# Another order of the stages on the five engines of a three-layer transformer kernel

**Trace summary.** How to read it: one execution, slowest core, us unless ns; L and a number is a source line. 1 busy time by engine, 2 the same in 40 slices (tenths; PEclk the granted TensorE clock), 3 DMA queues, 4 the chain that set the end, 5 groups by cost and what they waited for, 6 DMA issues and landing times.

```text
span 256.4 us, 6292 instructions; the slowest of 8 cores (251.4 to 256.4 us)
## 1 busy us (share of the span) xinstructions
PE 229.4 (89%) x1977; PEld 174.5 (68%) x1977; DVE 201.2 (78%) x661; ACT 158.7 (62%) x559; POOL 113.8 (44%) x165
## 2 busy tenths in 40 slices
...
GB/s 80 223 128 134 133 168 236 95 17 88 135 213 114 167 173 81 215 167 246 229 201 173 184 165 205 125 124 127 139 109 0 3 4 41 3 0 0 4 3 42
DMA packets 37296, 30.08 MB, mean 117 GB/s; under 512 B 2960, under 2 KB 35984, under 8 KB 37136
## 3 DMA queue, kind: packets, MB, share of 16 engines
...
## 4 chain that ended last, share of the span: by engine, by line
PE 69%; ACT 9%; DMA 8%; issue 5%; DVE 4%; POOL 3%; SPq 1%; DVEq 0%; ACTq 0%
PE bank L793 16%; PE bank L814 15%; PE bank L620 6%; PE bank L720 5%; PE bank L711 5%; ACT probs L898 4%; PE bank L731 3%; PE bank L649 3%; DMA cross_weights<-in_cross_weights 3%; PE bank L694 3%; PE bank L746 3%; PE bank L683 2%; DMA keys_lo<-qk_parts 2%; DMA ctx_squares<-in_values 2%; DVE qk_parts L1070 1%
## 5 line engine op out<-in xcount | busy, mean ns | idle before, releaser
L1162 DVE SCALAR_TENSOR_TENSOR t<-bank,gate,t 128x256 f32<-128x256 f32 x124 | 51.8, 475 | 2.1 <-PE bank L814 2.1
L956 ACT ACTIVATE ctxT<-bank 128x512 f16<-128x512 f32 x32 | 19.1, 597 | 49.0 <-PE bank L793 32.4
L814 PE MATMUL bank<-vals_hi,ctxT 128*128 128x256 f16 x256 | 48.1, 273 | 0.1
L900 ACT ACTIVATE probs<-bank,neg_max 128x128 f32<-128x128 f32 x96 | 33.7, 367 | 3.4 <-DVE neg_max L1085 2.8
L814 PE MATMUL bank<-vals_lo,ctxT 128*128 128x256 f16 x128 | 34.9, 273 | 0.0
L1149 DVE SCALAR_TENSOR_TENSOR ctxT<-bank,ctxT 128x512 f16<-128x512 f32 x32 | 22.0, 688 | 10.2 <-ACT ctxT L956 9.9
L814 PEld LDWEIGHTS bank<-vals_hi,ctxT 128*128 128x128 f16 x256 | 25.1, 98 | 5.2 <-issue 2.1
L720 PE MATMUL bank<-shape_constants,probs 128*128 128x128 f32 x160 | 24.8, 278 | 1.7 <-ACT probs L898 1.4
L898 ACT ACTIVATE probs<-rel_shifted,neg_max 128x128 f32<-128x128 f32 x64 | 24.7, 395 | 0.0
L793 PE MATMUL bank<-x2T_hi,keys_hi 128*128 128x256 f16 x128 | 24.5, 273 | 0.0
L793 PE MATMUL bank<-x2T_lo,keys_hi 128*128 128x256 f16 x128 | 24.4, 273 | 0.0
(11 more groups left out here) (152 smaller groups left out, 537.4 us busy)
## 6 DMA issues: line engine op xcount, KB each, us to landing
...
```

What stands on the lines that cost most here:

```text
L814: ins = nc.tensor.matmul(banks[bank][:, t * D:(t + 1) * D], hT[q % 2][hp][:, j * width + t * P:j * width + (t + 1) * P], vals[vp][:, e, :] ...
L900: ins = nc.scalar.activation(pr[:, k % 2, i, :], banks[score_bank(k)][:, i * S:(i + 1) * S], ACT.Exp, bias=nmax[:, k % 2, i:i + 1], accum_ ...
L956: nc.scalar.activation(hT[q % 2][0], banks[hidden_bank(q)][:], ACT.Relu).then_inc(h_hi, 1)
L1162: nc.vector.scalar_tensor_tensor(acc[:, b], part, own, acc[:, b], ALU.mult, ALU.add).then_inc(y_added, 1)
```

**Starting point.**

- time, median of 3 runs: 256.19 us (255.58, 256.19, 256.67)
- the profiled execution: its time: 258.18 us
- its span on the slowest core: 256.4 us (the cores: 251.4 to 256.4)
- busy: TensorE (PE): 229.4 us, 89%
- busy: VectorE (DVE): 201.2 us, 78%
- busy: ScalarE (ACT): 158.7 us, 62%
- busy: GpSimd (POOL): 113.8 us, 44%
- chain that ended last: PE 69%, ACT 9%, DMA 8%, issue 5%, DVE 4%, POOL 3%
- DMA: 30.08 MB, mean 117 GB/s

**Task.**

```python
def reference(x, ctx_1024, g_xattn, g_ffn, ...):      # x, ctx: (32, 128, 256) float32
    # cross attention: 16 heads of 16, keys and values from the context
    x = x + jnp.tanh(g_xattn[0]) * _L0_xattn_ref(_layernorm(x), ctx_1024, Wq, bq, Wkv, bkv, Wo, bo)
    # ragged attention: 8 heads of 32; slice e of 4 uses the first 256 / 2**e channels
    x = x + jnp.tanh(g_ffn[0]) * _L0_ffn_ref(_layernorm(x), ...)
    # decayed running sum of ctx * ctx over the tokens (r = 0.9 * r + kv), times the normalized x
    x = x + jnp.tanh(g_xattn[1]) * _L1_xattn_ref(_layernorm(x), ctx_1024, ctx_1024)
    # attention with relative positions, then 32 experts with the 4 best gates per token
    x = x + jnp.tanh(g_ffn[1]) * _L1_ffn_ref(_layernorm(x), ...)
    return x

def _L1_ffn_ref(src, ...):
    ...
            att = jax.nn.softmax((ac + bd) * scale, axis=-1)
            attn_out = jnp.einsum('bhij,bjhd->bihd', att, v).reshape(Bs, Ss, Ds) @ wo
            src = src + attn_out
            x2 = _layernorm(src, ln2_g, ln2_b)
            sel = jax.nn.sigmoid(x2 @ sel_w)
            scores, idx = jax.lax.top_k(sel, K)
            gate = (jax.nn.one_hot(idx, E, dtype=sel.dtype) * scores[..., None]).sum(-2)
            h = jax.nn.relu(jnp.einsum('bsd,edh->bseh', x2, keys))
            moe_out = jnp.einsum('bseh,ehd,bse->bsd', h, values, gate)
            return src + moe_out
```

**Modification.** The five lists in `ORDER` are replaced by others. They hold the same stages, with the same instructions, sizes and semaphores; only their sequence on SyncE, GpSimd, TensorE, ScalarE and VectorE differs. The diff, cut to the beginning and to the stretch of steps 5 to 9 (the expert part differs in small swaps of neighbours; its end is nearly as before):

```diff
--- before.py
+++ after.py
@@ -141,85 +141,85 @@
...
 ORDER = dict(
     sp="""
-        place:0.0 fetch:0.0 place:0.1 fetch:1.0 place:1.0 stage:0.0 place:1.1 stage:1.0 place:2.0 fetch:2.0 place:2.1 fetch:3.0 place:3.0 fetch:4.0 place:3.1
-        stage:2.0 place:4.0 stage:3.0,4.0 place:5.0 fetch:5.0 stage:5.0,6.0,7.0 place:6.0 pos_store:0.0 pos_load:0.0 place:7.0 stage:8.0,9.0 rel_store:8.0,8.1
+        place:0.0 fetch:0.0 place:0.1 fetch:1.0 place:1.0 stage:0.0 place:1.1 stage:1.0 place:2.0 fetch:2.0 place:2.1 stage:2.0 fetch:3.0 place:3.0,3.1
+        fetch:4.0 place:4.0 fetch:5.0 stage:3.0 place:5.0 stage:4.0,5.0,6.0,7.0 place:6.0 pos_store:0.0 pos_load:0.0 place:7.0 stage:8.0,9.0 rel_store:8.0,8.1
         rel_load:8.0 rel_store:8.2 rel_load:8.1 rel_store:8.3 rel_load:8.2 rel_store:9.0 rel_load:8.3 rel_store:9.1 rel_load:9.0 rel_store:9.2 rel_load:9.1
...
     pool="""
-        clear:0.0 rstd:0.0,1.0,2.0 clear:1.0 rstd:3.0 bias:0.0 selectors:0.0 square:0.0 clear:2.0 scale:0.0 split_low:0.0 square:1.0 scale:0.1 split_low:0.1
...
+        rstd:0.0,1.0,2.0,3.0 clear:0.0 bias:0.0,1.0 clear:1.0,2.0 square:0.0 scale:0.0,0.1 square:1.0 selectors:0.0 scale:1.0,1.1 split_low:0.0 bias:2.0
...
     pe="""
-        input_T:0.0 qk:0.0 input_T:1.0 qk:1.0 input_T:2.0 scores:0.0 qk:2.0 scores:0.1 transpose:0.0 scores:0.2 v:0.0 transpose:0.1 scores:0.3 input_T:3.0
...
-        out:2.0 decayed:3.0 qk:5.0 scores:4.0 transpose:3.2 scores:4.1 inverse_T:3.0 transpose:3.3 values:3.0,3.1 v:4.0 values:3.2 transpose:4.0 input_T:6.0
-        values:3.3 transpose:4.1 scores:5.0 out:3.0 scores:5.1 qk:6.0 inverse_T:4.0 transpose:5.0 values:4.0,4.1 out:4.0 positions:0.0 v:5.0 input_T:7.0
-        transpose:5.1 qk:7.0 scores:6.0 values:5.0 inverse_T:5.0 values:5.1 scores:6.1 input_T:8.0 v:6.0 out:5.0 qk:8.0 transpose:6.0 scores:7.0 stack:8.0,8.1
-        scores:7.1 rel:8.0 stack:8.2 rel:8.1 stack:8.3 rel:8.2 v:7.0 inverse_T:6.0 transpose:6.1 rel:8.3 v:8.0 rel:8.4 transpose:7.0 input_T:9.0 rel:8.5
-        scores:8.0 values:6.0 qk:9.0 transpose:7.1 rel:8.6 inverse_T:7.0 scores:8.1 rel:8.7 stack:9.0 values:6.1 stack:9.1 rel:9.0 values:7.0 out:6.0 rel:9.1
-        scores:8.2 values:7.1 stack:9.2 rel:9.2,9.3 out:7.0 transpose:8.0 rel:9.4 scores:8.3 v:9.0 rel:9.5,9.6 stack:9.3 transpose:8.1 rel:9.7 scores:9.0
...
+        input_T:0.0 qk:0.0 input_T:1.0 qk:1.0 input_T:2.0 scores:0.0 qk:2.0 scores:0.1 input_T:3.0 transpose:0.0 scores:0.2 v:0.0 scores:0.3 transpose:0.1
...
+        decayed:2.0 transpose:2.3,3.0 inverse_T:2.0 values:2.1 scores:3.2 v:3.0 input_T:5.0 values:2.2,2.3 scores:3.3 transpose:3.1 out:2.0 scores:4.0 qk:5.0
+        decayed:3.0 inverse_T:3.0 transpose:3.2 values:3.0 transpose:3.3 values:3.1 scores:4.1 v:4.0 transpose:4.0 values:3.2,3.3 input_T:6.0 transpose:4.1
+        scores:5.0 out:3.0 values:4.0 scores:5.1 inverse_T:4.0 qk:6.0 values:4.1 transpose:5.0 out:4.0 positions:0.0 v:5.0 input_T:7.0 transpose:5.1
+        values:5.0 qk:7.0 scores:6.0 values:5.1 inverse_T:5.0 scores:6.1 input_T:8.0 v:6.0 out:5.0 qk:8.0 transpose:6.0 scores:7.0 stack:8.0,8.1 rel:8.0
+        stack:8.2 rel:8.1 stack:8.3 rel:8.2 v:7.0 transpose:6.1 inverse_T:6.0 rel:8.3 v:8.0 rel:8.4 transpose:7.0 input_T:9.0 rel:8.5 scores:7.1,8.0 rel:8.6
+        qk:9.0 values:6.0 rel:8.7 values:6.1 inverse_T:7.0 transpose:7.1 stack:9.0,9.1 scores:8.1 rel:9.0 values:7.0 out:6.0 stack:9.2 rel:9.1 values:7.1
+        scores:8.2 transpose:8.0 rel:9.2,9.3 scores:8.3 out:7.0 rel:9.4 v:9.0 transpose:8.1 rel:9.5,9.6 values:8.0 scores:9.0 transpose:8.2 values:8.1 rel:9.7
...
     act="""
-        input_copy:0.0 high:0.0 input_copy:1.0 high:1.0 input_copy:2.0 tanh:0.0 exp:0.0 high:2.0 exp:0.1,0.2 input_copy:3.0 exp:0.3 copy_pT:0.1 split_high:0.0
...
-        copy_pT:4.0 inverse_copy:4.0 split_high:3.1 high:6.0 copy_pT:5.0 split_high:4.0 exp:5.1 pos_high:0.0 input_copy:7.0 split_high:4.1 high:7.0
-        split_high:5.0 inverse_copy:5.0 exp:6.0 input_copy:8.0 exp:6.1 split_high:5.1 high:8.0 copy_pT:6.0 stack_copy:8.0,8.1 rel_copy:8.0 stack_copy:8.2
-        rel_copy:8.1 stack_copy:8.3 rel_copy:8.2 exp:7.0 rel_copy:8.3 inverse_copy:6.0 rel_copy:8.4 input_copy:9.0 rel_copy:8.5 exp:7.1 split_high:6.0
-        high:9.0 rel_copy:8.6 inverse_copy:7.0 rel_copy:8.7 copy_pT:7.0 stack_copy:9.0,9.1 rel_copy:9.0 exp:8.0 rel_copy:9.1 split_high:6.1 rel_copy:9.2
-        exp:8.1 rel_copy:9.3 stack_copy:9.2 rel_copy:9.4 copy_pT:8.0 split_high:7.0 rel_copy:9.5 exp:8.2 rel_copy:9.6 split_high:7.1 exp:8.3 rel_copy:9.7
-        stack_copy:9.3 exp:9.0 split_high:8.0 inverse_copy:8.0 exp:9.1 split_high:8.1 copy_pT:9.0 input_copy:10.0 split_high:9.0 exp:9.2,9.3 high:10.0
-        inverse_copy:9.0 split_high:9.1 expert_copy:8.0 stack_copy:10.0 rel_copy:10.0 stack_copy:10.1 rel_copy:10.1 router_exp:8.0 stack_copy:10.2
-        rel_copy:10.2 expert_copy:9.0 stack_copy:10.3 rel_copy:10.3 input_copy:11.0 router_exp:9.0 hid_high:0.0 rel_copy:10.4 split_high:10.0 rel_copy:10.5
...
+        input_copy:0.0 high:0.0 input_copy:1.0 high:1.0 input_copy:2.0 tanh:0.0 exp:0.0 high:2.0 exp:0.1 input_copy:3.0 exp:0.2 copy_pT:0.1 exp:0.3,1.0
...
+        split_high:3.0,3.1 inverse_copy:4.0 exp:5.0 high:6.0 decayed_copy:3.0 split_high:4.0 copy_pT:5.0 exp:5.1 pos_high:0.0 input_copy:7.0 split_high:4.1
+        high:7.0 split_high:5.0 inverse_copy:5.0 split_high:5.1 input_copy:8.0 exp:6.0,6.1 high:8.0 copy_pT:6.0 stack_copy:8.0,8.1 rel_copy:8.0 stack_copy:8.2
+        rel_copy:8.1 stack_copy:8.3 rel_copy:8.2 exp:7.0 rel_copy:8.3 inverse_copy:6.0 rel_copy:8.4 input_copy:9.0 rel_copy:8.5 split_high:6.0 exp:7.1
+        rel_copy:8.6 high:9.0 rel_copy:8.7 inverse_copy:7.0 copy_pT:7.0 stack_copy:9.0,9.1 rel_copy:9.0 exp:8.0 rel_copy:9.1 stack_copy:9.2 rel_copy:9.2
+        split_high:6.1 copy_pT:8.0 rel_copy:9.3 exp:8.1 rel_copy:9.4 split_high:7.0 rel_copy:9.5 exp:8.2 rel_copy:9.6 exp:8.3 rel_copy:9.7 split_high:7.1,8.0
+        stack_copy:9.3 exp:9.0 inverse_copy:8.0 split_high:8.1 exp:9.1 split_high:9.0 input_copy:10.0 copy_pT:9.0 exp:9.2,9.3 high:10.0 inverse_copy:9.0
+        split_high:9.1 expert_copy:8.0 stack_copy:10.0 rel_copy:10.0 stack_copy:10.1 router_exp:8.0 rel_copy:10.1 stack_copy:10.2 rel_copy:10.2
+        expert_copy:9.0 stack_copy:10.3 rel_copy:10.3 router_exp:9.0 input_copy:11.0 hid_high:0.0 rel_copy:10.4 split_high:10.0 high:11.0 rel_copy:10.5
...
     dve="""
-        norm:0.0,0.1 scale_queries:0.0 norm:1.0,1.1 low:0.0 norm:2.0,3.0,2.1 low:1.0 max:0.0 constants:0.0 norm:3.1 max:0.1 low:2.0 copy_pT:0.0 max:0.2
...
-        inverses:3.0 norm:6.1 low:5.0 max:4.0,4.1 copy_pT:3.2,3.3 norm:6.2 heads:3.0 copy_pT:4.1 copy_v:4.0 max:5.0 update:3.0 norm:7.0 inverses:4.0 max:5.1
-        norm:7.1 heads:4.0 low:6.0 update:4.0 norm:8.0,7.2 inverses:5.0 copy_v:5.0 norm:8.1 pos_low:0.0 copy_pT:5.1 norm:8.2 max:6.0 low:7.0 norm:8.3 max:6.1
-        heads:5.0 copy_v:6.0 update:5.0 norm:9.0 low:8.0 max:7.0 norm:9.1 inverses:6.0 norm:9.2 copy_v:7.0 norm:9.3 max:7.1 copy_v:8.0 copy_pT:6.1
-        inverses:7.0 low:9.0 max:8.0 heads:6.0 copy_pT:7.1 max:8.1 update:6.0 norm:10.0 heads:7.0 max:8.2 norm:10.1 update:7.0 copy_v:9.0 max:8.3
-        norm:10.2,11.0 max:9.0 copy_pT:8.1 inverses:8.0 copy_pT:8.2 max:9.1 copy_pT:8.3 norm:11.1,10.3 heads:8.0 max:9.2 copy_pT:9.1 max:9.3 update:8.0
...
+        norm:0.0,0.1 scale_queries:0.0 norm:1.0 low:0.0 norm:1.1,2.0,2.1,3.0 low:1.0 max:0.0 norm:3.1 constants:0.0 max:0.1 low:2.0 max:0.2 copy_pT:0.0
...
+        inverses:3.0 norm:6.1 low:5.0 copy_pT:3.2 norm:6.2 max:4.1 copy_pT:3.3 heads:3.0 copy_v:4.0 inverses:4.0 copy_pT:4.1 max:5.0 update:3.0 norm:7.0
+        max:5.1 norm:7.1 heads:4.0 low:6.0 update:4.0 norm:8.0,7.2 copy_v:5.0 norm:8.1 pos_low:0.0 copy_pT:5.1 norm:8.2 inverses:5.0 low:7.0 norm:8.3
+        heads:5.0 max:6.0,6.1 copy_v:6.0 update:5.0 norm:9.0 low:8.0 norm:9.1 inverses:6.0 max:7.0 norm:9.2 copy_v:7.0 norm:9.3 copy_pT:6.1 copy_v:8.0 max:7.1
+        inverses:7.0 low:9.0 heads:6.0 max:8.0 copy_pT:7.1 max:8.1 update:6.0 heads:7.0 norm:10.0 max:8.2 norm:10.1 update:7.0 copy_v:9.0 copy_pT:8.1 max:8.3
+        norm:11.0 max:9.0 norm:10.2 copy_pT:8.2 inverses:8.0 norm:10.3 copy_pT:8.3 max:9.1 heads:8.0 norm:11.1 max:9.2 copy_pT:9.1 max:9.3 update:8.0
...
 )
```

More of the change, by code:

```diff
@@ L146 @@
         rel_load:8.0 rel_store:8.2 rel_load:8.1 rel_store:8.3 rel_load:8.2 rel_store:9.0 rel_load:8.3 rel_store:9.1 rel_load:9.0 rel_store:9.2 rel_load:9.1
-        rel_store:9.3 rel_load:9.2,9.3 fetch:6.0 stage:10.0,11.0,12.0,13.0 rel_store:10.0,10.1 rel_load:10.0 rel_store:10.2 rel_load:10.1 stage:14.0
-        rel_load:10.2 rel_store:10.3 rel_load:10.3 rel_store:11.0,11.1 rel_load:11.0,11.1 rel_store:11.2 rel_load:11.2 rel_store:11.3 rel_load:11.3 stage:15.0""",
+        rel_store:9.3 rel_load:9.2,9.3 fetch:6.0 stage:10.0,11.0,12.0,13.0 rel_store:10.0 rel_load:10.0 rel_store:10.1,10.2 rel_load:10.1 rel_store:10.3
@@ L149 @@
```

(34 more changed lines are left out.)

53 lines of the change are left out of this document (41 added, 12 removed).

**Predicted.** TensorE was taken to bound the kernel, with no work removed, so only waits counted: 256.2 us minus 0.6 us of idle time between 80 and 130 us, other terms about 0, gives 255.6 us; range 252.9 to 258.0 us, 8 times in 10.

**After the run.** The edit cost 0.91% of the run time.

The changed kernel took 258.19 us (median of 17 runs) and the kernel before 255.95 us beside it: ratio 1.0091, with a 95% interval from 1.0069 to 1.0112. It is slower by 0.9%; a kernel faster by 0.2% was forecast. Two of the 17 runs (262.52 and 284.53 us) and the like in the other kernels fell in a second, slower state and are left out of every ratio.

The account below looks back on a forecast made before the run.

Parts of the forecast that it names:

- The step that failed: Between 80 and 130 us: of TensorE's 6.3 us of idle time besides the placing wait, the new order wins about 0.6 us.
- The start: At the start, the 2.2 us wait for the second normalization changes form: keys placed earlier, transposed input later; net 0.
- The placing DMA of step 7: The 2.8 us wait before step 7's scores stays; its DMA starts at most 0.7 us earlier, expected about 0.
- The expert part: In the experts' stretches TensorE is busy 53.44 of 55 and 42.81 of 43 us; the new order gives about 0.
- The named way to slower: Step 6's maximum and exponential, behind step 8's normalization and input copy, delay ScalarE 1 to 2 us; if not hidden, 257.7 us.

**Why the prediction was wrong.**

The forecast was 255.6 us, no change or a small gain; measured were 258.19 us beside 255.95 us, a ratio of 1.0091. Kernels that mix the old and the new lists, cut where both have done the same stages, showed where it came from.

- **Main cause.** The new order is slow in two places, and together they hold the whole loss: the ratio is 1.0091 for the whole change, 1.0053 with the old order put back between 105 and 142 us, 1.0057 with two swaps of neighbours at 83 us, and 0.9986 with both. The step from either one alone to both, 0.7%, is clear of noise (intervals of 0.3 to 0.4% to each side). The step from the whole change to either one alone, 0.35 to 0.4%, is about as large as its uncertainty.
- **First place: VectorE against GpSimd at 83 us.** The new beginning moves GpSimd against VectorE by 0.23 us. The normalization of step 8's input then takes 1.33 us instead of 0.43 us, because it ends 0.15 us behind a GpSimd instruction that started almost together with it, and TensorE waits 1.66 us instead of 0.33 us for it. The stretch from 79 to 105 us takes 27.3 us (median of the cores) instead of 26.5 us, and 26.6 us with two swaps of neighbours, one on GpSimd against the collision and one on ScalarE, without which the gain was given back (1.0084 with the GpSimd swap alone). Behind the old beginning the new lists of this stretch cost nothing (0.9988), with one VectorE stage, the reciprocals of step 5, at its old place; whether that stage alone makes the shift wasn't tried. The Trainium skill, SBUF — State Buffer, section "Who interferes with whom", says that VectorE and GpSimd share a pair of ports, that a VectorE instruction in a mode that uses two ports, which this operation (tensor_scalar) can enter, and a GpSimd instruction exclude each other, and that the one that issues first keeps the pair to its end. The trace agrees that one waits for the other in full: the blocked instruction ended 0.15 us behind GpSimd's in both kernels. It doesn't bear out who goes first by the recorded starts: VectorE's, 83.17 us, was 0.02 us ahead of that of the GpSimd instruction that it waited for.
- **Second place: the clock between 105 and 142 us.** The new order brings TensorE to half clock (1.2 GHz) for 4.0 to 6.5 us of this stretch in four kernels that have it, against 1.8 to 3.5 us in the five with the old one (one profiled execution each), and the stretch takes 34.4 to 35.0 us instead of 33.2 to 33.9 us. The mean granted clock of the whole executions, 8 to 53 of them for each kernel, is 0.979 to 0.982 with the new order there and 0.985 to 0.987 with the old one. Part of the loss is not clock: on cores that stayed at full clock in this stretch the new order took 33.7 us (only 2 cores of 32) and the old one 33.2 us (17 cores of 40).
- **The step that failed** is the one that gave the new order 0.6 us of TensorE's idle time between 80 and 130 us, beside the wait for the placing DMA ("of its other 6.3 us of idle time I give the new order about 0.6 us"), with every duration kept as it was. In its place the stretch from 79 to 105 us grew by 0.9 us (median of the cores) and the one from 105 to 142 us by 1.0 us. Idle time between 80 and 130 us fell by 0.2 us only, from 6.6 to 6.4 us in the mean of the 8 cores (the 9.1 us of the forecast were those of one core), while TensorE's busy time rose, since its granted clock there fell from 0.97 to 0.93. An order changes not only the waits but how long the same instructions take.
- **The start: right.** The forecast had the gain of earlier placed keys and the loss of a later input cancel. The queries of step 7 start at 80.2 us with the old beginning and at 80.0 us with the new one (means of 16 and 56 cores, single cores 77 to 83 us in the two kernels compared). TensorE's wait for the second normalization did grow, to 2.8 us, but another of 0.7 us behind it went.
- **The placing DMA of step 7: the wait was mis-sized.** It was taken as 2.8 us that stay. That was the slowest core of the kernel before; the median of its 8 cores was 0.2 us, and after the change it was 0. There was next to nothing in it to win or to keep. That the DMA would start no earlier was right (issued 4.45 us behind the start of step 7's queries, 4.46 us before); TensorE comes to it 0.9 us later.
- **The expert part: not 0.** From the first expert product to the second half of the experts it takes 63.1 us with the new lists and 63.6 us with the old ones, a gain of 0.5 us that was forecast as 0; the rest up to the end costs 0.1 us.
- **The named way to slower** (257.7 us, through exponentials of step 6 delayed on ScalarE by 1 to 2 us) had the side and nearly the size, and this is luck: the delay came, and it was not the cause. The first of them comes 2.9 us later than before, counted from step 7's queries. But with the new lists from 79 to 105 us alone it comes 2.0 us later and the ratio is 0.9988, and with both slow places undone 2.5 us later and the ratio is 0.9986. What cost time there was VectorE's late normalization.
- **What stays open.** The stretches account for 1.5 to 1.7 us: 0.9 us at 83 us, 1.0 to 1.2 us between 105 and 142 us, minus 0.5 us plus 0.1 us behind; the slowest core is 2.3 us slower. Over all executions that count in the ratios the mean span of the cores rose from 252.0 to 253.8 us and that of the slowest core from 254.2 to 256.5 us, so 1.8 us are lost in the mean and 0.5 us in the spread between the cores. That half clock falls on some cores and not on others fits this, but wasn't tested by itself. Nor was it tried which stages between 105 and 142 us make the clock fall, or what makes up the half microsecond that is lost there at full clock.
